# Half of the queries first, one product for the gate's weights, x ahead of the first operands on one queue, and new instruction orders

**Profiler page.** How to read it: one execution, slowest core, us unless ns; L and a number is a source line. 1 busy time by engine, 2 the same in 40 slices (tenths; PEclk the granted TensorE clock), 3 DMA queues, 4 the chain that set the end, 5 groups by cost and what they waited for, 6 DMA issues and landing times.

```text
span 132.7 us, 4068 instructions; the slowest of 8 cores (130.8 to 132.7 us)
## 1 busy us (share of the span) xinstructions
PE 122.4 (92%) x1458; PEld 99.4 (75%) x1458; DVE 74.4 (56%) x308; ACT 61.1 (46%) x224; POOL 42.0 (32%) x74
## 2 busy tenths in 40 slices
PE   4979979999997999998999999999999999999992
PEld 4946757787876977886979997887888886755560
DVE  3163574659729059674341244367656866598752
ACT  4017573888944247674233222214354444434340
POOL 2030335385993235393001001020441501240510
PEclk9999999999999999999999999999999999999999
DMA  2999880411603307760000000001000000000000
GB/s 43 238 265 352 158 277 24 115 33 40 213 4 104 138 6 160 78 241 0 0 5 2 5 0 2 0 0 45 0 0 0 0 5 0 2 20 5 0 10 12
DMA packets 5043, 8.64 MB, mean 65 GB/s; under 512 B 736, under 2 KB 1824, under 8 KB 5024
## 3 DMA queue, kind: packets, MB, share of 16 engines
q1 hardware_dynamic: 4880, 7.98, 22.5%
q10 hardware_dynamic: 144, 0.41, 1.2%
HBM read 8.12 MB, written 0.13 MB: 62 GB/s over the span
## 4 chain that ended last, share of the span: by engine, by line
PE 72%; DVE 11%; issue 6%; DMA 4%; ACT 3%; POOL 1%; POOLq 0%; DVEq 0%; ACTq 0%
PE bank L946 10%; PE score L971 6%; PE bank L913 6%; PE bank L848 5%; PE bank L864 5%; PE bank L783 4%; PE bank L1037 4%; PE score L974 4%; DMA x_tok<-in_x 4%; PE score L836 4%; PE bank L879 3%; PE bank L869 3%; PE bank L816 3%; PE bank L807 2%; PE score L1010 2%
## 5 line engine op out<-in xcount | busy, mean ns | idle before, releaser
L369 POOL TENSOR_TENSOR prob<-prob,inv_sum 128x256 f32<-128x256 f32 x32 | 19.2, 617 | 22.2 <-DVE inv_sum L584 22.0
L483 ACT ACTIVATE state<-bank 128x4 f32<-128x4 f32 x64 | 11.1, 173 | 29.3 <-PE bank L946 28.8
L946 PEld LDWEIGHTS bank<-gated,half_a 128*128 128x128 f32 x126 | 18.8, 189 | 6.0 <-DVE gated L681 4.5
L681 DVE SCALAR_TENSOR_TENSOR gated<-bank,state 128x4 f32<-128x4 f32 x63 | 10.1, 160 | 22.2 <-ACT state L483 21.4
L946 PE MATMUL bank<-gated,half_a 128*128 128x4 f32 x126 | 21.5, 241 | 0.1
L783 PE MATMUL bank<-ident 128*128 128x128 f32 x92 | 18.0, 311 | 1.8 <-POOL ident L421 1.8
L415 POOL TENSOR_TENSOR hid<-gu,chosen 128x256 f32<-128x256 f32 x16 | 9.8, 617 | 25.3 <-DVE chosen L724 15.5
L446 ACT ACTIVATE prob<-score,row_min 128x256 f32<-128x256 f32 x32 | 14.9, 471 | 6.1 <-PE bank L848 3.2
L364 POOL TENSOR_TENSOR rstd<-mean_var,minus_half 128x1 f32<-128x1 f32 (+1 forms) x8 | 4.6, 574 | 37.5 <-DVE mean_var L547 37.5
L783 PEld LDWEIGHTS bank<-ident 128*128 128x128 f32 x92 | 13.8, 174 | 1.9 <-issue 1.8
L589 DVE COPY pt<-bank 128x512 f32<-128x512 f32 x16 | 11.0, 688 | 4.3 <-PE bank L848 3.8
(11 more groups left out here) (136 smaller groups left out, 222.8 us busy)
## 6 DMA issues: line engine op xcount, KB each, us to landing
expert<-in_gate_w SPq DMA_DIRECT2D x4, 256.0 KB, 3.5
expert<-in_up_w SPq DMA_DIRECT2D x4, 256.0 KB, 4.6
expert<-in_down_w SPq DMA_DIRECT2D x4, 256.0 KB, 5.6
q_mk<-in_q_mk SPq DMA_DIRECT2D x2, 256.0 KB, 7.2
v_w<-in_v SPq DMA_DIRECT2D x2, 256.0 KB, 8.1
mv<-in_mv SPq DMA_DIRECT2D x2, 256.0 KB, 6.7
q_mk<-in_q_mk SPq DMA_DIRECT2D x1, 512.0 KB, 9.0
v_w<-in_v SPq DMA_DIRECT2D x1, 512.0 KB, 9.5
```

Source lines behind the costliest of these rows:

```text
L369: nc.gpsimd.tensor_tensor(pb, pb, inv_sum[:, i % 2, e:e + 1].to_broadcast([P, KW]), ALU.mult).wait_op(s_inv, i + 1, GE).then_inc(s_pn, 1)
L483: nc.scalar.activation(of_step(state[:, h, :], t), of_step(B_Z[h][:, 0:TH], t), ACT.Tanh).wait_op(s_z, t + 1, GE).then_inc(s_st, 1)
L946: nc.tensor.matmul(of_step(B_Z[t // SH][:, 0:TH], t), half_a[:, 0, :], gated[:, (t - 1) % 2, :], start=False, stop=True, skip_group_check= ...
```

**Old kernel.**

| what | before |
|---|---|
| time, median of 2 runs (lowest, highest) | 133.56 us (133.28, 133.83) |
| the profiled execution's own time, and its span | 134.29 us, 132.7 us |
| busy: TensorE, VectorE, ScalarE, GpSimd | 122.4, 74.4, 61.1, 42.0 us |
| x, 128 KB: issued at, used at | 1.07 us, 6.26 us |
| ctx_k, 397.5 KB on ScalarE's queue: issued at, issue to landing | 1.06 us, 5.4 us |
| shared_gu, 64 KB, later: issue to landing | 1.9 us |
| granted TensorE clock, mean | 0.999 |

**Reference program.**

```python
x = x + tanh(g_xattn[0]) * cross_attention(layernorm(x), ctx, ctx)   # 16 heads of 64, own keys and 128 memory keys
x = x + tanh(g_ffn[0]) * sign_ffn(layernorm(x))                      # 128 -> 512 -> 512 -> 128, weights +1 or -1
x = x + tanh(g_xattn[1]) * recurrence(layernorm(x), ctx, ctx)
x = x + tanh(g_ffn[1]) * experts(layernorm(x))                       # 32 experts of width 64, 8 chosen by groups, and a shared one

def step(carry, xs):                       # the recurrence, over the 64 tokens
    r, state = carry
    qt, kt, vt = xs
    r = decay * r + kt * vt
    retained = (qt * r).reshape(B, D)
    inp = retained @ Wi.T + bi
    gate = sigmoid(inp @ Wg.T + bg)
    blended = gate * state + (1.0 - gate) * inp
    state = tanh(blended @ A.T + inp @ Bm.T)
    return (r, state), state @ Wo.T + bo
```

**Patch.** The first half of x is normalised, transposed and multiplied by the query weights first (`tr0:0`, `qp`); the second half's query products are made later in two groups of four (`qg`) and evicted by VectorE (`qf`). The gate's weights are multiplied by the input's weights once (`wg`), so that the gate and the input of the recurrence are projected side by side from `retained`; the factor of the norm is put in afterwards by a transposed row (`R1`, `Rc`, `sc2`). x, then a smaller ctx_k that holds the first key and query weights, stand in front on SyncE's queue; ScalarE issues no transfer. The transposes of the probabilities, the second FFN layer and the experts' products are split into smaller stages, and all four lists are new.

```diff
...
-warm:0,26 kp:0 kp:1 kp:2 tr0 vp:0 qp:0 kp:3 vp:1 qp:1 sc:0 qp:2 vp:2 sc:1 qp:3 vp:3 sc:2 kp:4 vp:4 tp:0 qp:4 sc:3 ou:0 kp:5 vp:5 tp:1 qp:5 sc:4 ou:1
...
+warm:0,19 tr0:0 kp:0 qp:0 tr0:1 sc:0 qp:1 kp:1 vp:0 kp:2 kp:3 qp:2 vp:1 sc:1 sc:2 qp:3 tp:0,0 tp:0,1 vp:2 kp:4 sc:3 ou:0 qp:4 tp:1,0 vp:3 tp:1,1 kp:5
+qp:5 vp:4 tp:2,0 tp:2,1 ou:1 sc:4 sc:5 ou:2 kp:6 vp:5 qp:6 tp:3,0 tp:3,1 vp:6 kp:7 qp:7 tp:4,0 tp:4,1 ou:3 sc:6 sc:7 ou:4 tp:5,0 tp:5,1 vp:7 qg:0 pj:0
+pj:1 pj:2 tp:6,0 tp:6,1 ou:5 sc:8 sc:9 ou:6 tp:7,0 tp:7,1 pj:3 pj:4 wg ou:7 pj:5 pj:6 pj:7 qg:1 tp:8,0 tp:8,1 T0:0 sc:10 sc:11 L1:0,0 L1:1,0 tp:9,0
+L1:2,0 L1:3,0 L2:0,0 L2:1,0 L2:2,0 L2:3,0 tp:9,1 L2:4,0 L2:5,0 L2:6,0 L2:7,0 L2:8,0 L2:9,0 L2:10,0 L2:11,0 L2:12,0 L2:13,0 L2:14,0 L2:15,0 L3:0,0
+tp:10,0 L3:1,0 ou:8 sc:12 sc:13 tp:10,1 T1:0 ou:9 Wi:0 R1:0 tp:11,0 tp:11,1 ou:10 sc:14 Bm:0 Zd:0 sc:15 st:1 tp:12,0 tp:12,1 pj:8 st:2 ou:11 st:3
+tp:13,0 tp:13,1 st:4 ou:12 st:5 tp:14,0 tp:14,1 pj:9 st:6 ou:13 st:7 pj:10 tp:15,0 tp:15,1 st:8 ou:14 st:9 pj:11 pj:12 st:10 ou:15 st:11 pj:13 pj:14
...
+st:33 warm:1,5 st:34 warm:1,1 T2:0 warm:1,1 st:35 lg:0 G:0,0,0 st:36 G:0,0,1 U:0,0,0 U:0,0,1 st:37 G:1,0,0 G:1,0,1 st:38 U:1,0,0 U:1,0,1 warm:1,1
...
+        B_TR = (score[1][:, 0, 2 * P:3 * P], score[1][:, 1, 2 * P:3 * P])
...
         def wk_of(j):
-            return ctx_k[:, T + P * j:T + P * j + P] if j < 4 else k2[:, P * (j - 4):P * (j - 4) + P]
+            if j < 2:
+                return q_mk[0][:, 0:P] if j else ctx_k[:, T:T + P]
+            return kv0[:, P * (j - 2):P * (j - 2) + P] if j < 4 else k2[:, P * (j - 4):P * (j - 4) + P]
 
         def wq_of(j):
-            return columns(q_mk, False, j)
+            return columns(q_mk, False, j) if j else ctx_k[:, T + P:T + 2 * P]
...
                 sp.dma_start(x_tok[:].rearrange("p h d -> p (h d)"), a["x"]).then_inc(s_x, 16)
+                sp.dma_start(ctx_k[:], a["ctx_k"]).then_inc(s_ctx_k, 16)
                 sp.dma_start(q_mk[0][:], a["q_mk0"]).then_inc(s_q_mk[0], 16)
-                sp.dma_start(v_w[0][:], a["v0"]).then_inc(s_v_w[0], 16)
+                sp.dma_start(kv0[:], a["kv0"]).then_inc(s_kv0, 16)
                 sp.dma_start(q_mk[1][:], a["q_mk1"]).then_inc(s_q_mk[1], 16)
+                sp.dma_start(mv[:, MVCUTS[0]], a["mv"][:, MVCUTS[0]]).then_inc(s_mv[0], 16)
                 sp.dma_start(k2[:], a["k2"]).then_inc(s_k2, 16)
-                sp.dma_start(mv[:, MVCUTS[0]], a["mv"][:, MVCUTS[0]]).then_inc(s_mv[0], 16)
...
-                sp.wait_ge(s_s, 1)
+                sp.wait_ge(s_s, 3)
                 sp.dma_start(wo[:], a["wo"]).then_inc(s_wo, 16)
                 sp.dma_start(mv[:, MVCUTS[1]], a["mv"][:, MVCUTS[1]]).then_inc(s_mv[1], 16)
-                sp.wait_ge(s_s, 3)
+                sp.wait_ge(s_s, 4)
+                sp.dma_start(l1_w[:], a["l1_w"]).then_inc(s_l1w, 16)
                 sp.dma_start(signs[:], a["signs"]).then_inc(s_signs, 16)
                 sp.dma_start(bo0[:], a["bo0"].partition_broadcast(P)).then_inc(s_bo0, 16)
                 sp.wait_ge(s_s, 5)
-                sp.dma_start(l1_w[:], a["l1_w"]).then_inc(s_l1w, 16)
...
+                def inputs(h):
+                    nc.gpsimd.tensor_scalar(inp[:, h, :], scaled[:, h, 0, :], cols[:, COL_BI:COL_BI + 1], None,
+                                            ALU.add).wait_op(s_sc2[h], 1, GE).then_inc(s_inp[h], 1)
...
-                def inputs(h):
-                    nc.scalar.activation(inp[:, h, :], B_FB[h][:, 0:TH], ACT.Identity,
-                                         bias=cols[:, COL_BI:COL_BI + 1]).wait_op(s_pi[h], 1, GE).then_inc(s_inp[h], 1)
+                def deviation_row(h):
+                    nc.scalar.copy(dev_row[:, h, :], B_FA[h][:, 3 * TH:4 * TH]).wait_op(s_tr2[h], 1, GE).then_inc(s_row[h], 1)
 
                 def gates_of(h):
-                    nc.scalar.activation(gate_of(h), B_FA[h][:, 0:TH], ACT.Tanh, bias=half_bg[:],
-                                         scale=0.5).wait_op(s_pg[h], 1, GE).then_inc(s_gate[h], 1)
+                    if h == 0:
+                        act.wait_ge(s_wge, 2)
+                    nc.scalar.activation(gate_of(h), scaled[:, h, 1, :], ACT.Tanh, bias=half_bg[:],
+                                         scale=0.5).wait_op(s_sc2[h], 1, GE).then_inc(s_gate[h], 1)
...
-                act.dma_start(ctx_k[:], a["ctx_k"]).then_inc(s_ctx_k, 16)
...
+                def gate_weights(n):
+
+                    if n == 0:
+                        nc.vector.tensor_copy(gate_in[:], B_KQ[:, 0:P]).wait_op(s_wgp, 1, GE).then_inc(s_wge, 1)
...
+                def second_queries(g):
+                    js = slice(HP // 2 * g, HP // 2 * g + HP // 2)
+                    nc.vector.scalar_tensor_tensor(out=q_t[:, js, TH:T], in0=B_KQ[:].rearrange("p (j t) -> p j t", t=TH), scalar=-0.125,
+                                                   in1=neg_q[:, js].unsqueeze(2).to_broadcast([P, HP // 2, TH]), op0=ALU.mult,
+                                                   op1=ALU.add).wait_op(s_qg, g + 1, GE).then_inc(s_qf, 1)
...
+                def scale_inputs(h):
+
+                    nc.vector.scalar_tensor_tensor(out=scaled[:, h], in0=B_FA[h][:, TH:3 * TH].rearrange("p (n t) -> p n t", t=TH), scalar=-0.5,
+                                                   in1=dev_row[:, h, :].unsqueeze(1).to_broadcast([P, 2, TH]), op0=ALU.mult,
+                                                   op1=ALU.mult).wait_op(s_row[h], 1, GE).then_inc(s_sc2[h], 1)
...
-                    nc.tensor.matmul(B_KQ[:, T:2 * T], wq_of(j), xt0[:], start=True,
-                                     stop=True).wait_op(s_q_mk[part_of(j)], 16, GE).then_inc(s_qp, 1)
+                    nc.tensor.matmul(B_KQ[:, T:T + TH], wq_of(j), xt0[:, 0:TH], start=True,
+                                     stop=True).wait_op(s_q_mk[part_of(j)] if j else s_ctx_k, 16, GE).then_inc(s_qp, 1)
+
+                def second_queries(g):
+                    if g == 0:
+                        pe.wait_ge(s_xnt, NH)
+                        pe.wait_ge(s_kd, HP)
+                        pe.wait_ge(s_qd, HP)
+                    else:
+                        pe.wait_ge(s_wge, 2)
+                    for n in range(HP // 2):
+                        mm = nc.tensor.matmul(B_KQ[:, TH * n:TH * n + TH], wq_of(HP // 2 * g + n), xt0[:, TH:T], start=True, stop=True)
+                    mm.then_inc(s_qg, 1)
+
+                def gate_weights():
+
+                    pe.wait_ge(s_qf, 1)
+                    nc.tensor.matmul(B_KQ[:, 0:P], l1_w[:, WI_ROWS, :], l1_w[:, WG, :], start=True, stop=True).wait_op(s_l1w, 16, GE)
+                    nc.tensor.matmul(B_KQ[:, P:P + 1], l1_w[:, WG, :], cols[:, COL_BI:COL_BI + 1], start=True, stop=True).then_inc(s_wgp, 1)
...
-                    transpose_x(B_FA[h], h, (4, 2)[h], s_t1[h])
+                    transpose_x(B_FA[h], h, 3, s_t1[h])
 
                 def project_in(h):
-                    pe.wait_ge(s_l1w, 16)
-                    nc.tensor.matmul(B_FB[h][:, 0:TH], l1_w[:, WI, :], retained[:], start=True, stop=True).wait_op(s_ret[h], 1, GE).then_inc(s_pi[h], 1)
+
+                    if h == 0:
+                        pe.wait_ge(s_wge, 2)
+                    for n, w in enumerate((l1_w[:, WI, :], gate_in[:])):
+                        mm = nc.tensor.matmul(B_FA[h][:, TH * (1 + n):TH * (2 + n)], w, retained[:], start=True, stop=True).wait_op(s_ret[h], 1, GE)
+
+                def deviation_row(h):
+                    nc.tensor.transpose(B_FA[h][:, 3 * TH:4 * TH], rstd[:, h:h + 1].to_broadcast([P, P]),
+                                        ident[:]).wait_op(s_nw[h], NEWTON * own_norm(2, h) + 2, GE).then_inc(s_tr2[h], 1)
 
                 def drive_inputs(h):
-                    nc.tensor.matmul(B_Z[h][:, 0:TH], l1_w[:, WB, :], inp[:, h, :], start=True, stop=False).wait_op(s_inp[h], 1, GE)
-
-                def project_gate(h):
-                    nc.tensor.matmul(B_FA[h][:, 0:TH], l1_w[:, WG, :], inp[:, h, :], start=True, stop=True).wait_op(s_inp[h], 1, GE).then_inc(s_pg[h], 1)
+
+                    pe.wait_ge(s_ha, 3)
+                    pe.wait_ge(s_inp[h], 1)
+                    nc.tensor.matmul(B_Z[h][:, 0:TH], mid_a[:], inp[:, h, :], start=True, stop=False).wait_op(s_u[h], 1, GE)
...
-                def expert_products(n, c, m, dst):
-
+                def expert_products(n, c, m, i, dst):
+
+                    cs = slice(P * i, P * i + P)
                     if m == 0:
-                        return nc.tensor.matmul(dst, x_f[:, 0, :], expert[:, n, CW * c:CW * c + CW], start=True, stop=True)
+                        return nc.tensor.matmul(dst[:, cs], x_f[:, 0, :], expert[:, n, CW * c + cs.start:CW * c + cs.stop], start=True, stop=True)
                     for half in range(2):
                         rows, at = slice(QT * half, QT * half + QT), CW * (2 * c + half)
```

(97 more changed lines are left out.)

215 lines of the change are left out of this document (109 added, 106 removed).

**After the run.** Run time went down by 2.6%.

| | before | after |
|---|---|---|
| ratio of the times, with its 95% interval | 1 | 0.974 (0.970 to 0.978) |
| executions of the kernel after that the ratio uses | | 129.6, 130.3, 130.5, 130.8 us |
| the profiled execution's own time | 134.29 us | 133.32 us |
| spans of its eight cores | 130.8 to 132.7 us | 126.1 to 131.8 us |
| TensorE busy, slowest core | 122.4 us | 118.4 us |

The change is faster by 2.6%, about 3.4 us. The ratio leaves out the executions in which some cores lost granted TensorE clock or which were over 1.5% above the fastest, 9 of 13 of the kernel after (132.0 to 143.3 us, the profiled one among them) and 3 of 10 of the kernel before (136.5 to 138.4 us); over all of them the medians are 133.3 and 133.9 us.

A forecast was written before the change was run, and what follows sets the result against it. Bounds: the wait for x, then TensorE's load, then 63 dependent steps and 17.7 us of experts. 133.6 - 2.2 - 0.5 - 1.5 - 0.2 = 129.2 us, 8 times in 10 between 126.6 and 131.8.

The forecast's parts named there:

- Halved products fill the gaps more evenly, 1.5 us: The 63 dependent steps: at most 6 us to win with evenly filled gaps, of which a quarter was counted, 1.5 us.
- The start gives 2.2 of its 3 to 4 us: Start: first scores 3 to 4 us earlier; useful TensorE work about 1 us earlier and 1.2 less idle, 2.2 us.
- The chain before the first step, 0.5 us, by the merged gate and the shorter wait for the norm: Before the first step: no separate gate projection, state transpose not waiting for Newton steps, VectorE scaling replacing ScalarE's pass: 0.5 us.
- The last stage, 0.2 us less: Last stage, the experts after the steps: its work is cut finer too, put at 0.2 us less.
- Weights that come too late: Earlier attention waits for weights at the old rate; small instructions add 0.03 us per step (2 us); ends at 133.8 us.

The follow-up runs named there:

- the old lists behind the new head: Kernel after up to step 12; from step 13 the kernel before's four engine lists, each split product as two parts side by side: ratio 0.993 (0.989 to 0.997).
- the new lists behind the old head: Kernel before up to step 12, then split products and the kernel after's lists, with the old gate's operations laid in: 137.3 us at least, ratio 1.032.

**Why the prediction was right, and where it was not.**

The forecast was 129.2 us and faster by over 2%; the kernel ran in 129.6 to 130.8 us where the clock held, 0.974 of before. The total is right; of its four terms two hold roughly, one had the wrong mechanism and one the wrong sign. That the total fits so well is in part luck: the start was forecast 0.6 us too high and what follows it up to the first step 0.35 too low, and idle times on single cores, which the forecast did not have, make the slowest core gain less (3.4 us in time) than the median core of the profiled executions (4.1 us, 131.5 to 127.35).

The main cause of the gain is the order of the work, above all of TensorE's, in two places of nearly the same size, and not the transfer of x or the merged product by themselves. Up to the first tanh TensorE starts its real work 0.9 us earlier, behind 19 instead of 26 idle transposes, and waits less (2.0 instead of 2.8 us on two cores at full clock); the median core is there 2.4 us earlier (54.8 to 52.4 us). From the first tanh to the end it takes 74.6 instead of 76.4 us, 1.8 us less, and that lies in steps 1 to 35, where the fillers (the other work laid between the steps) are dealt out so that few steps are overfull. With everything else of the new kernel kept and only the old lists put back from step 13 on, the ratio to the kernel before was 0.993 instead of 0.974, or 2.5 of the 3.4 us; 1.2 of these came from step 14, where the two orders were joined, and from the way I laid the gate into the old order, which leaves about 1.3 for the lists from step 13 on and 2.1 for what stands ahead of them. The split between the two is thus known to about half a microsecond, no better. Inside the head, normalising one half first, the new order and the finer transposes were not tried one by one; putting the transfer of ctx_k back beside that of x cost about 1 us of it.

- "Halved products fill the gaps more evenly, 1.5 us": the mechanism holds and the size too, with 1.8 us, but not where the expert products were halved. A step needs 0.84 us from tanh to tanh whatever stands in it, as long as its fillers fit beside it. Before, 18 of 63 steps held more and took 1.01 to 1.35 us; after, 4 did. In steps 13 to 24 the new order takes 10.33 us and the old one 11.17, and the split products in the old order take 11.1: the halving is no gain of its own, the pieces are only small enough to move. In steps 36 to 55, those of the experts, the new kernel takes 17.26 instead of 19.23 us, but it does less in them: 79 of the TensorE instructions for expert products in halves, where the old order has 100 done. They come later, and from step 36 to the end both kernels take 44.0 us.
- "The start gives 2.2 of its 3 to 4 us": the mechanism holds and the size is between 1.5 and 2.3. The first scores come 4.3 us earlier on the median core and the first half's residual 1.55 us, or 2.3 on the cores without a stall. Of the two parts, the earlier useful work was forecast at 1 us and is 0.9; the idle time up to that residual was to lose 1.2 us and lost 0.6 on the median core. TensorE has 2.7 us more to do between the two (27.16 against 24.50 us), as its load was only moved behind the scores. That x should come first was given too much weight: ctx_k put behind x in the old kernel, nothing else changed, measured 0.998, because warm-ups and key products stand ahead of the transposes in its list. In the new kernel, putting the transfers back side by side measured 0.983 against 0.974, part of it through the clock of three cores, which had waited 1.3 to 1.7 us for x.
- "The chain before the first step, 0.5 us, by the merged gate and the shorter wait for the norm": this step failed. From the FFN's residual to the first tanh both kernels need 6.5 us. The shorter wait is real: the transpose for the state starts 1.75 instead of 2.66 us after the residual. But from there to the first tanh the new path, with its transposed row, its copy and its scaling, takes 4.7 instead of 3.8 us, and that eats it; the forecast had the scaling as a mere exchange for the old pass. What came earlier by 0.85 us is the FFN stretch ahead of it (10.05 to 9.2 us on the median core), where the new order leaves TensorE 0.05 us idle instead of 0.77. In the new order the deferred norm is needed: with the old gate put back in the new kernel TensorE stands 1.50 us for the norm and the stretch takes 7.5 us. It pays for the order, and does not shorten the chain beyond what the old order had.
- "The last stage, 0.2 us less": the sign was wrong, from the last tanh to the end it is 17.5 before and 18.0 after. With the old lists it is 17.5. Steps 61 and 62 are slow as well (2.03 and 1.34 us, the first also with six idle transposes of 0.8 us in it): products of the last quarters that used to stand after the recurrence were drawn into it, while more of the first half's experts were left over from the steps before. By step 60 the new kernel is 3.8 us ahead since the first tanh, and at the end 1.8. With the old lists behind the new head, step 56 to the end takes 24.8 us, with the new ones 26.7; as the new ones reach step 56 2.1 us earlier with less done, the two are nearly even.
- Weights that come too late, the forecast's way to a slower kernel, are not seen: TensorE waits for a transfer of data 0.3 us on one core and not at all on the others. (Its two costs, 2.2 and 2 us on top of 129.2, add up to 133.4 and not to the 133.8 given.) The new kernel's slow cores lose 1.7 to 4.9 us to idle time in which TensorE waits for no other engine. By the Trainium skill, page "Runtime: NRT & Kernel Launch", section "Instruction fetch mechanics", each engine's instructions are refilled in blocks through a DMA queue while it runs, and the cost is "mostly hidden". The traces speak for such a refill that comes late: the profile lists a queue of the kind instruction (12 packets of 16 KB before, 13 after), and over the seven profiled executions TensorE has 44 idle times of more than 0.5 us between 14 and 60 us, beside the waits for the norm, and every one of them ends 1.2 to 1.6 us after the end of one of these packets, which are 4 to 11 us apart. The kernel before has six of the 44, of up to 1.7 us. No run changed the refills, so this is a match in time and not a test; it also was not hidden, with up to 3.3 us in one piece (the old lists behind the new head, core 6).

**What to carry to other kernels.**

Where a chain of small dependent steps leaves gaps, list the interval of every step: a mean of 0.94 us hid 43 steps at or near the floor (at most 0.92 us), two of 0.96 and 18 with too much in them, and only the last kind can be won. Cut fillers into pieces so that a gap can be filled without being overfilled, and move them; cutting without moving gains nothing. Then count what the steps hold: steps that are faster because their work now stands behind them have won nothing, so compare the time to the end of all the work. An earlier transfer pays only if the order of the engine behind it lets the earlier data through, so change the two together.

**What the runs showed of the hardware that I had not expected.**

TensorE's granted clock fell on single cores after short idle stretches. With 2.95 to 3.19 of 4 us busy around the second half's gate (the new lists behind the old head), one core of eight went to 0.53 and then 0.50 of full clock, which is 1.2 of its 2.4 GHz, and stayed there from 82 to 96 us; it ended 4 to 6 us behind the others. Core 7 with the same idle time kept the full clock. In the kernel before, with 3.87 of 4 us busy there, no core of the profiled execution lost it in these stretches; in 4 of 19 other executions of that kernel one core has a mean clock of 0.95. At the start it is the same: with the transfer of ctx_k put back beside x in the new kernel, TensorE stood 1.3 to 1.7 us for x on four cores; three of them then ran at half clock for some 3 us, the fourth did not. In the kernel after, core 0 stood for 1.7 us at 16 us and then ran at half clock from 18.4 to 21.8 us, while core 6 stood for 2.8 us and kept the full clock. The Trainium skill, page "TensorE: Matmul & The Clock Gate", section "What's actually happening", says that a monitor sets the clock by how busy the array has recently been; the trace agrees in kind, and it shows that equal idle time does not end equally on all cores.

A short wait in a chain that is otherwise full can thus cost more than its length: the layout with the waits around the gate lost 4.9 us to the clock between the first and the last tanh (62.8 us on core 6, 57.9 on core 7), twice what the new lists bring in the steps (2.4 us). It has 11 warm-ups between steps 27 and 32 instead of 13, but most of its idle time, 0.58 of 1.07 us, is the wait for the norm; which of the two set the clock off was not tried.
